# Two layer norms taken chunk by chunk at the ends of a graph network with LSTMs, with new written-out orders

## The chip, the cores and the metric

The kernel runs on one core of a Trainium2 chip. The metric is device time in microseconds (us) of one launch. TensorE (PE) multiplies matrices into PSUM, VectorE (DVE), ScalarE (ACT) and GpSimd (POOL) work on tiles of 128 partitions, and SyncE (SP) issues the DMAs. Each engine takes its own instructions strictly in order. A semaphore is the only thing that makes one engine wait for another.

## The reference

```python
x = layernorm(x + gnn0(x, adj))        # x: 128 batches x 128 nodes x 128 features
x = layernorm(x + gnn1(x, adj))
# gnn0: normalized adjacency, linear to 256, batch norm over all rows, relu, linear to 128, batch norm
# gnn1: h = relu(adj @ (x @ Wg0 + bg0)); h = relu(adj @ (h @ Wg1 + bg1))
for p in 1..4:                         # LSTM over windows of p steps of h, for each node position
    last = lstm_last(Wih[p], Whh[p], h cut into windows of p)
    h[last position of each window] = last
```

Both layer norms are over the 128 features, with no scale or shift of their own: per batch and node a mean and a variance, then (x - mean) / sqrt(var + eps).

## The kernel before

**Stages.** The first network's batch norms need all rows, so a first stage goes over the whole input in 32 chunks of 4 batches (512 columns) and leaves its result in SBUF. From there on the kernel works in 8 groups of 16 batches; a group is 4 chunks of 4 batches.

**A group's steps.** The *w* steps make the first layer norm's input: `yT` scales a chunk, `norm1` transposes it on PE (L666), `sum1` adds x (L1037), `stats1` takes the statistics of each batch (L961), and `moments1` turns them into mean and variance in stages a, b, c on DVE (L971 to L981), d on POOL (a power of -1/2, L1112), e on DVE (the shift, L983). `apply1` scales and shifts the four batches of a chunk, one instruction a batch, on DVE (L990) or ACT (L803). The *x* steps are the graph layers (`agg1`, `lin1`, `lin2`, `agg2`; `Lagg1`, `Llin1`, `Llin2` make the low halves of f16 pairs on DVE, L862, L1061) and the LSTMs of window 1 and 2. The *y* steps are the LSTMs of window 3 and 4, and the second norm: `norm2`, `sum2` (L1075), `stats2`, `moments2`, `apply2` (ACT L811, DVE L990), after which SP stores the chunk (L508).

**LSTM names.** `input.psc` and `hidden.psc` are the products of window p, step s, part c; `gates`, `c1` or `ig`, `fc` and `cell`, `tanh`, `h`, `hi` and `lo` (the f16 pair of h, `lo` at L1031 on DVE or L1128 on POOL) follow. The products of a step wait for `hi` and `lo` of the step before, and those of the next window for `lo` of the last one. A "+" marks units of the last group that run beside those of the group before it.

**Three threads at once.** Norm 1 of group g+1, the *x* work of group g and the *y* work of group g-1 run interleaved, so the second norm of a group falls at the end of the loop's round. The order of each engine's work is written out by hand in strings: `PE_FIRST`, `PE_LOOP`, `PE_LAST` and the same for ACT, DVE and POOL. FIRST runs once (norm 1 of groups 0 and 1 and the *x* work of group 0), LOOP six times, LAST once (*x* work of group 7, *y* work of groups 6 and 7). The table `AWAY` says which steps leave DVE: "a" for ACT, "p" for POOL.

**Moments by halves.** The moments of norm 1 and norm 2 are made for 8 batches (two chunks) at once, in every group: `some = slice(h * HALF, (h + 1) * HALF)`. A chunk's `apply` waits until the moments of its half are done. In the first group nothing else can run before the first `agg1`, and in the last group nothing follows the second norm but the stores. SP's queue is in order too: `store(GROUPS - 2)` and `store(GROUPS - 1)`, four stores of 256 KB each, are its last work.

Of the kernel before, what the change touches and what calls it, by code (L numbers as in the profile page):

```python
# [92 lines left out]
def gate_no(u, q):  # L93
# [21 lines left out]
    agg2.0 lin2.2 agg2.1 lin2.3 input.321 agg2.2 agg2.3 hidden.321 input.110 input.111 input.112 input.330
    hidden.330 input.113 input.210 input.331 hidden.331 input.211 input.220 input.410 hidden.220 input.411
    input.221 hidden.221 input.420 hidden.420 input.310+ input.421 hidden.421 input.311+ input.320+ hidden.320+
    input.430 hidden.430 input.321+ hidden.321+ input.431 hidden.431 input.330+ hidden.330+ input.331+ hidden.331+
    input.440 hidden.440 input.410+ input.441 input.411+ hidden.441 input.420+ hidden.420+ norm2.0 input.421+
# [1061 lines left out]
```

## Time and profile before

| | us |
|---|---|
| median of 3 runs | 773.71 (772.61 to 775.87) |
| the profiled execution's own time | 773.39 |
| its span in the profile | 771.6 |
| launch time outside the span | 1.8 |

The profile is of one execution. A row of a timeline gives start, length (first start to last end of the instructions merged in it), engine, source line, operation, tiles and count; the bracket is the engine's idle time before it and what ended that. Two neighbouring instructions of one engine overlap by some hundredths of a us, so that a group's length divided by its count is what one more of them costs. A row of a stretch gives its start and end, its length, the busy us (and instructions) of PE, PEld (PE's weight loads), DVE, ACT and POOL, then the granted share of TensorE's clock, the DMA engines' busy share and GB/s.

### The profile page before, as it was taken

How to read it: one execution, taken by the hardware profiler on the slowest of the kernel's cores; microseconds unless marked ns; L12 is line 12 of the kernel's file. 1: busy time of each engine (PE TensorE's matmuls, PEld its weight loads, DVE VectorE, ACT ScalarE, POOL GpSimd, SP SyncE). 2: the span in 40 equal slices, each digit the busy share in tenths (PEclk: the TensorE clock that was granted, in tenths of full speed). 3: DMA queues.
4: the chain of work that ended last, by engine and by line, in shares of the span. 5: the costliest groups of instructions: out<-in, count | busy, mean ns of one | idle time of the engine just before them, and what ended most of it. 6: DMA issues, size and time to landing. Idle time of an engine off the chain costs nothing.

```text
span 771.6 us, 15048 instructions
## 1 busy us (share of the span) xinstructions
PE 736.1 (95%) x5415; PEld 490.1 (64%) x5415; DVE 686.2 (89%) x1750; ACT 659.7 (85%) x1374; POOL 178.4 (23%) x151
## 2 busy tenths in 40 slices
PE   8999999788999999999999999999999999999992
PEld 7665444354677667756766686668656866656782
DVE  3999988689799999999999999999999999888698
ACT  4999799279789988989898989888988898798785
POOL 3654000111302330233024201411241133100123
PEclk9999999999999999999999999999999999999997
DMA  7442000110100030003000300020002000000002
GB/s 256 135 132 65 1 1 0 55 56 1 55 1 1 1 110 2 2 1 110 2 1 1 110 1 2 14 97 1 1 15 96 3 1 29 28 1 1 1 2 109
DMA packets 16057, 28.97 MB, mean 38 GB/s; under 512 B 2288, under 2 KB 3440, under 8 KB 15728
## 3 DMA queue, kind: packets, MB, share of 16 engines
q1 hardware_dynamic: 15984, 28.02, 11.1%
q8 instruction: 43, 0.70, 0.4%
q14 instruction: 30, 0.25, 0.1%
HBM read 19.62 MB, written 8.39 MB: 36 GB/s over the span
## 4 chain that ended last, share of the span: by engine, by line
PE 51%; DVE 23%; ACT 20%; issue 4%; POOL 1%; DVEq 0%; ACTq 0%; POOLq 0%
PE ps L523 49%; ACT gbuf_x L777 5%; ACT gbuf_y L777 5%; DVE z L990 3%; ACT z L777 3%; DVE lst_y L961 3%; ACT gbuf_x L790 2%; DVE z L1075 2%; PE ps L666 2%; ACT z L803 1%; DVE cell_x L1015 1%; DVE gbuf_x L1009 1%; DVE gbuf_x L1022 1%; DVE gbuf_x L1004 1%; ACT z L790 1%
## 5 line engine op out<-in xcount | busy, mean ns | idle before, releaser
L523 PE MATMUL ps<-z,W 128*128 128x256 f16 (+2 forms) x1872 | 310.0, 317 | 6.5 <-DVE z L1031 6.1
L523 PEld LDWEIGHTS ps<-z,W 128*128 128x128 f16 x1872 | 178.5, 98 | 110.1 <-DVE z L1031 9.0
L777 ACT ACTIVATE gbuf_x<-ps,gbias 128x512 f32<-128x512 f32 (+2 forms) x194 | 119.3, 668 | 4.3 <-PE ps L523 4.2
L777 ACT ACTIVATE gbuf_y<-ps,gbias 128x256 f32<-128x256 f32 (+1 forms) x252 | 114.2, 501 | 8.4 <-PE ps L523 8.3
L523 PE MATMUL ps<-hst_y,W 128*128 128x256 f16 (+1 forms) x840 | 114.5, 286 | 0.0
L777 ACT ACTIVATE z<-ps,gbias 128x336 f32<-128x336 f32 (+2 forms) x178 | 91.7, 577 | 11.6 <-PE ps L523 11.3
L523 PEld LDWEIGHTS ps<-hst_y,W 128*128 128x128 f16 x840 | 81.7, 98 | 21.1 <-DVE hst_y L1031 0.5
L1112 POOL TENSOR_TENSOR lmv_x<-lmv_x,minus_half 128x8 f32<-128x8 f32 x16 | 29.8, 1862 | 173.2 <-DVE lmv_x L981 173.2
L523 PE MATMUL ps<-hst_x,W 128*128 128x512 f16 (+2 forms) x312 | 60.8, 343 | 0.3 <-DVE hst_x L1031 0.2
L523 PE MATMUL ps<-z,hst_x 128*128 128x512 f32 x128 | 55.2, 593 | 1.1 <-ACT z L757 1.1
L862 DVE SCALAR_TENSOR_TENSOR z<-ps,z 128x512 f16<-128x512 f32 x64 | 43.2, 685 | 12.5 <-ACT z L820 7.1
L523 PE MATMUL ps<-gbuf_y,hst_x 128*128 128x512 f16 x219 | 52.5, 379 | 1.2 <-DVE gbuf_y L862 1.2
L757 ACT ACTIVATE z<-z,bn 128x512 f32<-128x512 f32 x64 | 48.1, 798 | 4.4 <-DVE bn L905 4.4
L790 ACT ACTIVATE gbuf_x<-cell_x 128x512 f32<-128x512 f32 (+2 forms) x57 | 34.9, 612 | 14.3 <-DVE cell_x L1015 13.3
L523 PEld LDWEIGHTS ps<-hst_x,W 128*128 128x128 f16 x312 | 30.2, 98 | 26.3 <-DVE hst_x L1031 1.0
L1022 DVE SCALAR_TENSOR_TENSOR gbuf_x<-gbuf_x 128x512 f32<-128x512 f32 (+2 forms) x57 | 37.6, 659 | 9.6 <-ACT gbuf_x L790 7.6
L523 PEld LDWEIGHTS ps<-z,hst_x 128*128 128x128 f32 x128 | 24.2, 190 | 31.7 <-issue 27.1
L1100 POOL TENSOR_TENSOR gbuf_y<-gbuf_y 128x512 f16<-128x512 f32 x32 | 37.0, 1158 | 28.5 <-ACT gbuf_y L725 28.5
L878 DVE BATCH_NORM_STATS2 hst_y<-z 128x6 f32<-128x512 f32 x64 | 40.8, 680 | 0.2 <-ACT z L735 0.2
L790 ACT ACTIVATE gbuf_y<-cell_y 128x256 f32<-128x256 f32 (+1 forms) x70 | 32.1, 459 | 9.7 <-DVE cell_y L999 6.5
L1112 POOL TENSOR_TENSOR lmv_y<-lmv_y,minus_half 128x8 f32<-128x8 f32 x16 | 28.6, 1790 | 45.0 <-DVE lmv_y L981 45.0
L523 PE MATMUL ps<-adj_t,z 128*128 128x128 f32 x256 | 32.4, 280 | 3.5 <-ACT gbuf_x L777 2.0
(160 smaller groups left out, 1411.3 us busy)
## 6 DMA issues: line engine op xcount, KB each, us to landing
gbuf_y<-in_xn_dram SPq DMA_DIRECT2D x32, 256.0 KB, 2.7
z<-in_xn_dram SPq DMA_DIRECT2D x32, 256.0 KB, 3.5
out_dram<-z SPq DMA_DIRECT2D x32, 256.0 KB, 2.0
gbuf_x<-in_WihT_dram SPq DMA_DIRECT2D x1, 1024.0 KB, 5.1
gbuf_x<-in_WhhT_dram SPq DMA_DIRECT2D x1, 1024.0 KB, 7.3
hst_x<-in_W1T_dram SPq DMA_DIRECT2D x1, 128.0 KB, 2.2
hst_x<-in_W2T_dram SPq DMA_DIRECT2D x1, 128.0 KB, 2.9
wg<-in_Wg_dram SPq DMA_DIRECT2D x2, 64.0 KB, 2.5
```

What stands on the lines that cost most here:

```text
L523: return pe.matmul(o, w, m, start=start, stop=stop, skip_group_check=True)
L666: last = pe.transpose(o[:, b * P:(b + 1) * P], yT[:, j % 2, b * P:(b + 1) * P], ident)
L757: a(z[:, h, cols(k)], z[:, h, cols(k)], ACT.Relu, bias=bn1[:, 3, h:h + 1], scale=bn1[:, 2, h:h + 1]).then_inc(r_act, 1)
L777: a(gate_buf(u, q), gate_bank(g, u, q), ACT.Tanh if q == "g" else ACT.Sigmoid, bias=gbias[:, at:at + 1], scale=scale).then_inc(g_a[t], 1)
L790: a(gate_buf(j, "i"), cell[t][:, j.c % 2, 0:j.n], ACT.Tanh).then_inc(tc_a[t], 1)
L862: return v.scalar_tensor_tensor(out=o, in0=full, scalar=scale, in1=high, op0=ALU.mult, op1=ALU.subtract)
L878: last = v.bn_stats(stats1[:, h, k, :], z[:, h, cols(k)])
L961: last = v.bn_stats(lst[t][:, j * CB + b, :], y[:, b * P:(b + 1) * P])
L990: last = v.tensor_scalar(o[:, at], y[:, at], lmv[t][:, g % 2, 5, k:k + 1], lmv[t][:, g % 2, 6, k:k + 1], ALU.mult, ALU.add)
L1022: v.scalar_tensor_tensor(out=gate_buf(u, "g"), in0=gate_buf(u, "o"), scalar=HS, in1=gate_buf(u, "i"), op0=ALU.mult, op1=ALU.mult).then_inc ...
L1100: gp.tensor_tensor(xp[:, k % 2, 1, :], x_ring[:, k % UNROLL, :], xp[:, k % 2, 0, :], ALU.subtract).then_inc(xl_p, 1)
L1112: gp.tensor_tensor(lmv[t][:, g % 2, 5, some], lmv[t][:, g % 2, 4, some], minus_half[:], ALU.pow).then_inc(rs_p[t], 1)
```

## The change

Norm 1 of group 0 (steps marked "-") and norm 2 of group 7 ("+") make their moments for 4 batches (one chunk) at a time: four sets in place of two. There the applies work on two batches at a time (half a chunk, eight steps in place of four), and the last group's stores are of half a chunk (eight stores of 128 KB in place of four of 256 KB). Stage e gets a semaphore of its own and may stand later in DVE's order than the next set's stages. `yT.1-` moves to DVE. All orders are new, and so is the table `AWAY`, for the middle groups too. The amount of matrix work is the same.

```diff
 PE_LOOP = """
-    hidden.321 lin2.0 lin2.1 input.330 hidden.330 lin1.2 agg2.0 input.331 hidden.331 lin1.3 norm1.2 input.410
-    lin2.2 agg2.1 input.411 norm1.3 input.420 lin2.3 agg2.2 hidden.420 agg2.3 input.421 hidden.421 input.110
...
-    input.441 hidden.441 input.211 norm2.0 norm2.1 input.220 hidden.220 norm2.2 input.221 hidden.221 norm2.3"""
...
+    hidden.321 input.330 norm1.1 hidden.330 lin2.0 lin1.3 input.331 norm1.2 lin2.1 hidden.331 norm1.3 input.410
+    lin2.2 agg2.0 lin2.3 agg2.1 agg2.2 input.411 agg2.3 input.420 hidden.420 input.421 hidden.421 input.110
...
+    input.441 hidden.441 input.211 input.220 norm2.0 norm2.1 hidden.220 norm2.2 input.221 hidden.221 norm2.3"""
...
 ACT_FIRST = """
-    yT.0- yT.1- yT.2- yT.3- yT.0 apply1.1- yT.1 agg1.0 agg1.1 lin1.0 lin1.1 apply1.3- agg1.2 lin2.0 yT.2 agg1.3
+    yT.0- yT.2- yT.3- yT.0 apply1.0- apply1.1- apply1.3- agg1.0 yT.1 agg1.1 apply1.4- lin1.0 apply1.6- lin1.1
...
 ACT_LOOP = """
-    hi.113 gates.210.g tanh.440 gates.441.fi gates.210.o hi.440 gates.441.g tanh.210 gates.211.ig hi.210
-    gates.211.o gates.441.o tanh.441 hi.441 tanh.211 gates.220.figo apply1.3 tanh.220 gates.221.fig hi.220 apply2.0
-    gates.221.o tanh.221 apply2.1"""
+    hi.113 gates.210.go gates.441.fi tanh.210 gates.441.g tanh.440 gates.211.igo tanh.441 gates.441.o apply1.2
+    hi.441 tanh.211 gates.220.f hi.211 gates.220.igo apply1.3 tanh.220 gates.221.fig hi.220 apply2.0 gates.221.o
+    tanh.221 apply2.1"""
...
 ACT_LAST = """
+    gates.441+.fi hi.440+ gates.441+.go tanh.441+ hi.441+ apply2.0 apply2.1 apply2.0+ apply2.1+ apply2.2+ apply2.3+
+    apply2.4+ apply2.5+"""
...
 DVE_FIRST = """
-    sum1.0- sum1.1- stats1.0- stats1.1- moments1.0-.a moments1.0-.b moments1.0-.c sum1.2- stats1.2- moments1.0-.e
-    apply1.0- sum1.3- stats1.3- moments1.1-.a Lagg1.0 moments1.1-.b moments1.1-.c Lagg1.1 Llin1.0 moments1.1-.e
+    yT.1- sum1.0- sum1.1- stats1.0- moments1.0-.a moments1.0-.b moments1.0-.c stats1.1- sum1.2- moments1.1-.a
+    moments1.0-.e moments1.1-.b moments1.1-.c stats1.2- sum1.3- moments1.2-.a moments1.1-.e moments1.2-.b apply1.2-
+    moments1.2-.c stats1.3- Lagg1.0 moments1.3-.a moments1.2-.e moments1.3-.b moments1.3-.c Lagg1.1 apply1.5-
+    moments1.3-.e Llin1.0 apply1.7- Llin1.1 Lagg1.2 sum1.0 Lagg1.3 sum1.1 Llin1.2 stats1.0 Llin2.0 Llin2.1 sum1.2
...
 DVE_LOOP = """
-    cell.220 stats2.2 h.220 apply1.2 fc.221 moments2.0.e ig.221 sum2.3 stats2.3 cell.221 moments2.1.a moments2.1.b
+    fc.441 cell.440 ig.441 h.440 cell.441 h.210 hi.440 hi.210 lo.440 moments1.1.e c1.211 lo.210 h.441 sum2.0
+    stats2.0 h.211 sum2.1 stats2.1 lo.211 moments2.0.a ig.220 moments2.0.b cell.220 sum2.2 moments2.0.c stats2.2
+    h.220 fc.221 moments2.0.e ig.221 sum2.3 stats2.3 cell.221 moments2.1.a moments2.1.b moments2.1.c h.221 hi.221
...
 DVE_LAST = """
-    moments2.0+.c sum2.3+ stats2.2+ stats2.3+ moments2.0+.e moments2.1+.a moments2.1+.b moments2.1+.c apply2.2
-    apply2.3 moments2.1+.e apply2.2+ apply2.3+"""
+    stats2.3+ h.440+ moments2.1.a fc.441+ moments2.1.b lo.440+ ig.441+ moments2.1.c moments2.0.e cell.441+ sum2.0+
+    h.441+ stats2.0+ sum2.1+ moments2.0+.a stats2.1+ moments2.0+.b sum2.2+ moments2.0+.c moments2.1+.a stats2.2+
+    moments2.1+.b sum2.3+ moments2.1+.c moments2.2+.a moments2.1.e moments2.0+.e moments2.2+.b stats2.3+
+    moments2.2+.c moments2.3+.a moments2.3+.b moments2.1+.e moments2.3+.c apply2.2 moments2.2+.e apply2.3
+    moments2.3+.e apply2.6+ apply2.7+"""
...
 POOL_LOOP = """
-    c1.311 fc.320 moments1.0.d lo.420 c1.110 lo.430 fc.441 moments1.1.d lo.210 lo.441 moments2.0.d lo.220
-    moments2.1.d"""
+    c1.311 fc.320 lo.311 fc.321 lo.331 c1.411 moments1.0.d c1.110 fc.440 moments1.1.d lo.441 fc.220 moments2.0.d
+    lo.220 moments2.1.d"""
...
 AWAY = {
-    "c1": {"p": {"110", "311", "311+"}},
-    "fc": {"p": {"320", "320+", "321+", "440+", "441"}},
-    "hi": {"a": {"113", "210", "220", "320", "321", "321+", "330+", "331", "411+", "420+", "421", "421+", "430", "431", "431+", "440", "441", "441+"}},
-    "lo": {"p": {"210", "220", "420", "420+", "421+", "430", "441", "441+"}},
+    "c1": {"p": {"110", "311", "411"}},
+    "fc": {"p": {"220", "320", "320+", "321", "321+", "330+", "440"}},
+    "hi": {"a": {"112", "113", "211", "220", "310+", "320", "320+", "330", "330+", "331", "331+", "410", "421", "421+", "430+", "431+", "440+", "441", "441+"}},
+    "lo": {"p": {"220", "311", "320+", "331", "430+", "431+", "441", "441+"}},
...
-    "apply1": {"a": {1, 3}},
-    "apply2": {"a": {0, 1}},
+    "apply1": {"a": {"0-", "1-", 2, 3, "3-", "4-", "6-"}},
+    "apply2": {"a": {0, "0+", 1, "1+", "2+", "3+", "4+", "5+"}},
...
+        def by_chunk(t, g):
+            return g == (0 if t == "x" else GROUPS - 1)
...
+        def moment_rows(t, g, h):
+            n = CB if by_chunk(t, g) else HALF
+            return slice(h * n, (h + 1) * n)
...
+        def rows(t, g, i):
+            n = CB // 2 if by_chunk(t, g) else CB
+            return i * n, n
...
             def store(g):
                 for j in range(GCH):
-                    sp.wait_ge(*chunk_done("apply2", o_s, g, j))
-                    sp.dma_start(out[:, g * GC + j * CH:g * GC + (j + 1) * CH], x1[:, g % 3, cols(j)]).then_inc(stored[j], 16)
+                    w = CH // (2 if late(g) else 1)
+                    for i, (s, n) in enumerate(apply_done("apply2", o_s, g, j)):
+                        sp.wait_ge(s, n)
+                        at = j * CH + i * w
+                        sp.dma_start(out[:, g * GC + at:g * GC + at + w], x1[:, g % 3, at:at + w]).then_inc(stored[j], 16)
...
+            def shifts(t, g, h, e_s):
+                some = moment_rows(t, g, h)
+                dve.wait_ge(rs_p[t], moments_before(t, g) + h + 1)
+                v.tensor_tensor(lmv[t][:, g % 2, 6, some], lmv[t][:, g % 2, 2, some], lmv[t][:, g % 2, 5, some],
+                                ALU.mult).then_inc(e_s, 1)
```

`agg1` of group 0 and the loads of group 1 wait for both halves of a chunk (`apply_done`).

## Rows read from the trace of the kernel before

**Rows 1.** Busy us by engine: a middle group, LAST until 740, the end
```profile
360.60:435.20 74.60, 73.75 (x576) 51.35 (x574) 70.05 (x189) 67.10 (x149) 17.99 (x13) 1.00 0.09 31
...
659.00:740.00 81.00, 81.00 (x619) 55.86 (x618) 63.57 (x136) 69.72 (x155) 9.75 (x10) 1.00 0.01 1
740.00:771.60 31.60, 17.82 (x182) 15.12 (x180) 28.08 (x110) 19.69 (x52) 10.21 (x9) 0.84 0.18 67
```

**Rows 2.** PE's waits from 211 to 660 us: total us, times, longest
```profile
PE ps L523 <- DVE z L1031: 4.2, 6, 0.7
```

**Rows 3.** Timeline of the first group's norm 1 and first agg1
```profile
142.69 5.53 PE L523 MATMUL ps<-W 128*128 128x512 f16 x17 [4.12 <-DVE W L862]
...
148.69 1.29 DVE L1037 TENSOR_TENSOR z<-ps,z 128x512 f32<-128x512 f32 x2 [6.05 <-PE ps L666]
...
149.90 1.64 DVE L961 BATCH_NORM_STATS2 lst_x<-z 128x6 f32<-128x128 f32 x8
...
152.39 1.64 POOL L1112 TENSOR_TENSOR lmv_x<-lmv_x,minus_half 128x8 f32<-128x8 f32 x1 [10.55 <-DVE lmv_x L981]
...
154.27 1.65 ACT L803 ACTIVATE z<-z,lmv_x 128x128 f32<-128x128 f32 x4 [3.20 <-DVE lmv_x L983]
...
155.44 2.05 PE L523 MATMUL ps<-adj_t,z 128*128 128x128 f32 x16 [0.63 <-DVE z L990]
...
161.69 1.16 PE L523 MATMUL ps<-adj_t,z 128*128 128x128 f32 x8 [0.57 <-DVE z L990]
```

**Rows 4.** POOL's power, ns min/median/max: on 8 columns; on 1 and 2
```profile
L1112 POOL TENSOR_TENSOR lmv_y<-lmv_y,minus_half x16: 1635/1667/2019, 269.7 to 764.4; 128x8 f32<-128x8 f32 x16
...
L1104 POOL TENSOR_TENSOR bn<-bn,minus_half x2: 555/632/710, 81.1 to 141.3; 128x2 f32<-128x2 f32 x1, 128x1 f32<-128x1 f32 x1
```

**Rows 5.** Busy us by engine from the first agg1 to the last wait of FIRST
```profile
155.40:186.70 31.30, 26.64 (x210) 16.83 (x211) 27.20 (x67) 25.42 (x45) 4.66 (x3) 1.00 0.11 34
```

**Rows 6.** Timeline of PE: that last wait of FIRST
```profile
186.68 0.38 PE L523 MATMUL ps<-z,W 128*128 128x512 f16 x1 [1.93 <-DVE z L1031]
```

**Rows 7.** Timeline at the end of a middle group's round
```profile
347.24 1.11 DVE L990 TENSOR_SCALAR z<-z,lmv_x 128x128 f32<-128x128 f32 x4
...
354.50 3.15 PE L523 MATMUL ps<-z,W 128*128 128x336 f16 x21 [0.72 <-DVE z L1031]
```

**Rows 8.** Busy us by engine in the middle and at the end of a round
```profile
390.50:408.50 18.00, 18.00 (x130) 12.47 (x129) 16.87 (x45) 18.00 (x42) 2.83 (x2) 1.00 0.01 1
408.50:429.10 20.60, 19.82 (x134) 12.37 (x133) 19.60 (x58) 17.76 (x38) 10.41 (x7) 1.00 0.04 14
```

**Rows 9.** Groups by form: a DVE product of 256 columns, POOL's lo of 256
```profile
L1009 DVE TENSOR_TENSOR gbuf_y<-gbuf_y 128x256 f32<-128x256 f32 x4 | 1.7, 419 | 0.3 <-ACT gbuf_y L777 0.3
...
L1128 POOL TENSOR_TENSOR hst_y<-gbuf_y,hst_y 128x256 f16<-128x256 f32 x7 | 9.4, 1336 | 46.0 <-ACT hst_y L817 46.0
...
L1128 POOL TENSOR_TENSOR z<-gbuf_y,z 128x256 f16<-128x256 f32 x7 | 4.7, 672 | 10.3 <-ACT z L817 10.3
```

**Rows 10.** Timeline of the end on DVE: first sums of group 7, last applies
```profile
756.92 1.29 DVE L1075 TENSOR_TENSOR z<-ps,z 128x512 f32<-128x512 f32 x2
...
766.44 2.14 DVE L990 TENSOR_SCALAR z<-z,lmv_y 128x128 f32<-128x128 f32 x8
```

**Rows 11.** Timeline of SP: two neighbouring issues of stores, and the last one
```profile
766.73 0.43 SPq L508 DMA_DIRECT2D out_dram<-z  x1
...
767.21 0.45 SPq L508 DMA_DIRECT2D out_dram<-z  x1
...
768.61 0.33 SPq L508 DMA_DIRECT2D out_dram<-z  x1
```

**Rows 12.** Stretches after the last issue: DMA share and GB/s stand last
```profile
769.00:769.50 0.50, 0.00 (x0) 0.00 (x0) 0.00 (x0) 0.00 (x0) 0.00 (x0) 0.50 1.02 377
...
770.50:771.00 0.50, 0.00 (x0) 0.00 (x0) 0.00 (x0) 0.00 (x0) 0.00 (x0) 0.50 0.27 98
```

**Rows 13.** The page's DMA issues: KB each, median us to landing
```profile
out_dram<-z SPq DMA_DIRECT2D x32, 256.0 KB, 2.0
```

More of the change, by code:

```diff
@@ L103 @@
 PE_FIRST = """
-    norm1.0- norm1.1- norm1.2- norm1.3- warm.9 warm.9 agg1.0 agg1.1 lin1.0 lin1.1 norm1.0 agg1.2 lin2.0 agg1.3
-    norm1.1 agg2.0 lin1.2 lin2.1 input.110 agg2.1 norm1.2 lin1.3 lin2.2 norm1.3 input.111 lin2.3 agg2.2 agg2.3
+    norm1.0- norm1.1- norm1.2- norm1.3- warm.9 warm.9 agg1.0 agg1.1 lin1.0 lin1.1 agg1.2 norm1.0 agg1.3 norm1.1
+    lin1.2 lin2.0 lin2.1 norm1.2 lin1.3 agg2.0 agg2.1 lin2.2 norm1.3 input.110 agg2.2 lin2.3 input.111 agg2.3
     input.112 input.113 input.210 input.211 input.220 hidden.220 input.221 hidden.221"""
@@ L115 @@
[L115 to L119, printed above, removed]
@@ new lines @@
+    agg1.0 agg1.1 agg1.2 input.310 agg1.3 input.311 input.320 lin1.0 lin1.1 lin1.2 lin2.0 lin2.1 hidden.320 lin1.3
+    lin2.2 agg2.0 lin2.3 input.321 agg2.1 agg2.2 agg2.3 hidden.321 input.110 input.111 input.112 input.330
+    input.113 hidden.330 input.210 input.331 hidden.331 input.211 input.220 hidden.220 input.410 input.221
+    input.411 hidden.221 input.420 hidden.420 input.310+ input.421 hidden.421 input.311+ input.320+ hidden.320+
+    input.321+ input.430 hidden.321+ hidden.430 input.330+ hidden.330+ input.431 hidden.431 input.331+ hidden.331+
@@ new lines @@
+    input.440 hidden.440 input.410+ input.441 hidden.441 input.411+ input.420+ hidden.420+ input.421+ hidden.421+
+    norm2.0 input.430+ hidden.430+ norm2.1 input.431+ hidden.431+ norm2.2 norm2.3 input.440+ hidden.440+ input.441+
+    hidden.441+ norm2.0+ norm2.1+ norm2.2+ norm2.3+"""
+ACT_FIRST = """
+    yT.0- yT.2- yT.3- yT.0 apply1.0- apply1.1- apply1.3- agg1.0 yT.1 agg1.1 apply1.4- lin1.0 apply1.6- lin1.1
+    agg1.2 agg1.3 yT.2 lin1.2 lin2.0 lin2.1 yT.3 lin1.3 agg2.0 lin2.2 gates.110.i agg2.1 gates.110.go agg2.2 lin2.3
+    tanh.110 gates.111.igo agg2.3 tanh.111 gates.112.igo gates.113.ig tanh.112 gates.113.o tanh.113 hi.112 hi.113
+    gates.210.igo gates.211.ig tanh.210 gates.211.o tanh.211 apply1.2 gates.220.fig hi.211 gates.220.o apply1.3
+    tanh.220 gates.221.figo hi.220 tanh.221"""
@@ L414, in before, with moments_before, moments_no, shifts_no @@
             return (X_LAST if u.thread == "x" else Y_UNITS)[u.k - 1]
-        STAGES = "abce"
+        STAGES = "abc"
         LAST_STAGE = len(STAGES)
-        def moments_no(g, h, stage):
-            return g * (2 * LAST_STAGE) + (LAST_STAGE * h + stage)
+        def by_chunk(t, g):
+            return g == (0 if t == "x" else GROUPS - 1)
+        def moments_before(t, g):
+            return 2 * g + (2 if t == "x" and g > 0 else 0)
+        def moments_no(t, g, h, stage):
+            return (moments_before(t, g) + h) * LAST_STAGE + stage
+        def shifts_no(t, g, j):
+            return moments_before(t, g) + (j if by_chunk(t, g) else j // 2) + 1
+        APPLY = {"apply1": "x", "apply2": "y"}
+        HALF_CHUNKS = {"x": [f"{i}-" for i in range(2 * GCH)], "y": [f"{i}+" for i in range(2 * GCH)]}
+        def apply_done(kind, sems, g, j):
+            t = APPLY[kind]
+            usual, halves = list(range(GCH)), HALF_CHUNKS[t]
+            for i in ((2 * j, 2 * j + 1) if by_chunk(t, g) else (j,)):
+                so_far = (halves if t == "x" and g > 0 else []) + usual * (g - 1 if t == "x" and g > 0 else g)
+                so_far += (halves if by_chunk(t, g) else usual)[:i + 1]
+                e = chunk_engine(kind, so_far[-1])
+                yield sems[e], sum(chunk_engine(kind, w) == e for w in so_far)
         def cols(j):
@@ L516, in _ @@
             for j in range(GCH):
[L517 removed]
+                sp.wait_ge(stored[j], 16 * (GROUPS + 2))
         @block.tensor
@@ L1040, in turn_c @@
                     elif kind == "moments1":
-                        moments("x", g, j, some, st_d, mv_d)
+                        if some == "e":
+                            shifts("x", g, j, mve_d)
+                        else:
+                            moments("x", g, j, some, st_d, mv_d)
                     elif kind == "apply1":
```

188 lines of the change are left out of this document (93 added, 95 removed), and 2 rows, old and new, of the table AWAY.

## The prediction

> **What bounds the kernel now.** I read the busy times by stretch first, then PE's waits, then the timelines at the three places where PE is not busy: the first norm, the seam between two groups, the end. In a middle group PE is busy 73.75 of 74.60 us, DVE 70.05, ACT 67.10 [rows 1]: PE sets the pace, with two engines close behind. Between 211 and 660 us PE waits long enough to be listed for one thing only, a low half made on DVE, six times, 4.2 us in all [rows 2]; it is `input.311` waiting for `lo.221`, 0.72 us at each seam [rows 7]. So the middle can give at most 0.85 us a group. In LAST, PE is busy 81.00 of 81.00 us until 740; after that DVE is the bound, busy 28.08 of 31.60 [rows 1], and its last apply starts at 766.44 and takes 2.14, to 768.58 [rows 10]: from 740 to there DVE is idle for only 28.58 - 28.08 = 0.50 us. In the first group PE waits for norm 1: `agg1.0` starts at 155.44, `agg1.2` at 161.69 [rows 3], and from 155.4 to 186.7 PE is idle 31.30 - 26.64 = 4.66 us [rows 5], 1.93 of them in one wait for `lo` before `input.211` [rows 6].
>
> **The first norm.** Nothing moves before 148.69: PE is in the 17 warm-up products until 148.2, and only then transposes [rows 3]. `yT.1-` on DVE falls into DVE's 6.05 us of idleness ahead of the first sum: free. Unit prices from [rows 3]: a sum 0.65, a chunk's statistics 0.82, an apply of one batch 0.41 on ACT; on DVE 1.11 / 4 = 0.28 [rows 7]. Stages a to c of one set fill the time from the end of the statistics, 151.54, to 152.39: 0.85; stage e the time from the power's end, 154.03, to 154.27: 0.24. The power on 4 columns is not in the trace; 1 column takes 0.56, 2 take 0.71, 8 at least 1.64 [rows 4], so it lies between 0.71 and 1.64, and the line through these gives 1.0.
>
> Chunk 0 now: two sums to 149.9, statistics to 150.7, a to c to 151.5, power to 152.5. DVE meanwhile does statistics, sum and stage a of others until 153.1; e to 153.3; four batches on ACT to 154.95. `agg1.0` starts 0.4 earlier. Chunk 1 gets its e after another chunk's statistics and sum, near 155.2, and its half on ACT ends by 156.1, when PE has just finished `agg1.0`. Chunk 2 gains more: its c comes near 156, its e near 157.7, and its halves are scaled by 159.3, while PE is in `lin1.0` and `lin1.1` until about 159.8; `agg1.2` starts there, 1.9 earlier than at 161.69. Two sets more cost DVE 2 x (0.85 + 0.24) = 2.2 at most; it scales 6 batches in place of 8, which returns 0.56; the rest hides under the waits of PE that go. If DVE had no such holes the 1.6 would come back late in `Llin` and `agg2`. Of PE's 4.66 idle us I leave the last wait (1.7, since `input.112` to `input.211` stand in the same order and `tanh`, `h`, `hi`, `lo` of unit 113 follow each other as before) and 1.2 of the others: 1.8 won after `agg1.0`, and 0.4 before it. **Front: -2.2.** Its ends are +0.5 (DVE late, nothing won) and -4.5 (0.4 and nearly all of the 4.66).
>
> **The middle groups.** From DVE to POOL go `c1.411`, `fc.220`, `fc.321`, `lo.311`, `lo.331`; back come `lo.210`, `lo.420`, `lo.430` (`fc.440` and `fc.441` change places, the `hi`s nearly cancel). At 0.42 for 256 columns [rows 9], 0.65 for 512 [rows 3] and some 0.5 for 336 between them, DVE loses 0.42 + 0.65 + 0.5 + 1.0 - 1.49 = 1.1 a group. At the seam the DVE chain to `lo.221` held `apply1.2`, 1.11 us [rows 7]; it now runs on ACT ahead of `hi.441`. The wait of 0.72 is shorter than this, so it goes: 6 x 0.72 = -4.3. What is late next: `lo.331`, on POOL 0.67 to 1.34 for 256 columns [rows 9] where DVE takes 0.42, so 0.25 to 0.9 later, ahead of `input.411`. Behind it on POOL wait `c1.411` and the power of norm 1; behind `input.411` all of PE. PE has `agg2.0`, `lin2.3` and `agg2.2` more to do before it, which hides the lower price and most of the upper one; I take 0.3 a round, +1.8. **Middle: -2.5**, ends -4.3 (no new wait) and +9.9 (second rival).
>
> The trace has PE busy in 73.75 of 74.60 us, and its weight loads in 51.35 [rows 1]. The Trainium skill (Perfetto Trace Analysis, "Identifying the Most-Contended Engine") says that the share of time with matmuls in flight is no good measure of how near TensorE is to its limit, and that the share of weight loads is a better one. By that PE has slack here, and a lighter DVE would show in the time; that is the third rival.
>
> **The end.** From `sum2.0+` at 756.92 to 768.58 [rows 10] DVE works without a pause. Of this four applies go to ACT, 4 x 0.27 = 1.07, and two sets of moments come, 2.2 as a chain, half of that where other work stands between the stages, as it does in the new order: 1.1. DVE's end stays. `hi.430+`, `hi.440+`, `lo.430+` and `lo.431+` leave DVE before it, `fc.440+`, `lo.420+` and `lo.421+` come: from 740 on some 0.5 less. ACT's four more batches, 1.65, run beside DVE.
>
> The stores are the other side. SP takes them in order, and group 6's last chunk, `apply2.3`, stands on DVE 1.3 us before the end (its own successor e and two halves, 0.24 + 1.07). Then eight issues follow where there were four. Two neighbours start 766.73 and 767.21, 0.48 apart, of which 0.43 is the issue itself; the last one took 0.33 [rows 11]. So the last issue starts 8 x 0.48 - 1.3 = 2.5 after DVE's end (1.7 at 0.38 each) where it started at once, 768.61. Some comes back: now the DMA engines are still full at 769.5 and done in 770.5 to 771.0 [rows 12], 2.0 after the last issue, and the span ends 1.0 later; half a chunk, issued without a queue ahead of it, moves in 0.35 us at 377 GB/s, and a store lands 2.0 us after its issue [rows 13] with its last 0.35 gone: 0.5 to 1.0 less. Net +0.7 to +2.0; I take +1.3, and with DVE's 0.5 **end: +0.8** (ends -0.8 and +2.5).
>
> The rows price an issue at 0.38 to 0.48, more than the 0.35 that its 128 KB take. The Trainium skill (DMA: Bandwidth & Descriptors, "Issuing engines are not separate DMA queues") calls the sequencer's time to start a DMA usually small beside the DMA itself. By the page the eight issues would add about nothing and the sum would be 768.2; by the row it is the sum below.
>
> **Sum.** 773.39 (span 771.6 and 1.8 around it) - 2.2 - 2.5 + 0.8 = **769.5**. The profiled execution lies 0.3 below the median of the runs, 773.71, which is less than their scatter. A change of 0.5%, 3.9 us, is about what a measurement of this kernel can tell from none; that line is 769.84.
>
> **The rivals.**
> *The middle gives nothing* (chance 0.22). The wait at the seam goes, and `lo.331`, `c1.411` or a gate on ACT takes its place at the same price. For it: PE has 0.85 us of slack a group and PE, DVE and ACT are each over 89% busy [rows 1], so a moved step meets a queue. Against: DVE, whose `lo` is the one listed wait, gets lighter. Time: 773.39 - 2.2 + 0.8 = 772.0.
> *Slower: ACT becomes the bound at the seam* (0.13). `apply1.1` stood in the stretch where ACT has no idle time at all; `apply1.2` and `apply1.3`, 4 x 0.41 = 1.65 us each, now both stand in the last 20.6 us of the round, where ACT is busy 17.76 [rows 8]. If its 2.84 idle us lie behind `tanh.211`, then `gates.220` and `gates.221`, which free the banks for `input.221` and `agg1.3`, come up to 1.65 later in six rounds, 9.9. At two thirds of that: 772.0 + 6.6 = 778.6. It decides from (2.2 - 0.8) / 6 = 0.23 us a round upward. Against: the middle stretch gets lighter by the same 1.65, so ACT arrives earlier.
> *DVE and not PE is the bound* (0.10). Then the 1.1 us a group show as well: 769.5 - 6 x 1.1 = 763. For it: 70.05 of 74.60 busy; against: 18.00 of 18.00 for PE in the middle [rows 8], with DVE idle there.
> The forecast has 0.55, its own range 766.5 to 772.
>
> **How the numbers follow.** Faster: 0.36 of the forecast's 0.55, as its lower ends reach farther, and 0.10 of the last rival: 0.46. Slower, over 777.6: 0.12 with the second rival and its neighbours. Same: the rest, 0.42. The range leaves out the worst of the second rival and the best of the third: 764.5 to 776.0.
>
> **What would show it.** `agg1.2` near 159.8; the power on 4 columns near 1.0; PE's wait before `input.311` gone and none over 0.3 before `input.411`; eight issues 0.4 to 0.5 apart behind DVE's end and the last landing some 1.3 later against DVE's end. A round over 74.9 us, or one under 73.7, would prove the middle wrong.

## The result and the profile after

The kernel after takes 766.20 us (median of 7 runs, 765.67 to 770.10), the kernel before in the same comparison 773.66 (7 runs, 772.21 to 775.87). The ratio (which is not the quotient of the two medians) is 0.9915, with a 95% interval from 0.9889 to 0.9940: some 6.6 us faster, between 4.6 and 8.6. The forecast was 769.5 with a range from 764.5 to 776.0. The profiled execution of after took 766.13, its span is 764.4; what follows divides up this span and that of before, 771.6.

Executions of one kernel differ by some 4 us before the first aggregation (last section), and a median of six runs moves with their mix. So the effect of an experiment is read in the trace, from the start of `agg1.0` of group 0 to the end of the span: 616.16 before, 609.60 after (609.18 in a second profile of after). Ratios stand beside it.

Where the 7.24 us of span went, stage by stage (starts of the named instructions in both traces):

| stage | before | after | change | forecast |
|---|---|---|---|---|
| start to `agg1.0` of group 0 | 155.44 | 154.80 | -0.65 | -0.4 |
| from there to `agg1.0` of group 1 | 44.03 | 40.63 | -3.39 | -1.8 |
| six rounds, to `agg1.0` of group 7 | 448.35 | 443.50 | -4.85 | -2.5 |
| from there to `sum2.0+` | 109.10 | 109.29 | +0.18 | -0.5 |
| `sum2.0+` to VectorE's end | 11.66 | 11.21 | -0.45 | 0 |
| VectorE's end to the end of the span | 3.01 | 4.92 | +1.91 | +1.3 |

The second profile of after has 108.98 in the fourth row, so the +0.18 there is no difference that can be told from none.

The first norm, the answer to [rows 3, 6]: a timeline of after (start, duration, engine, line, operation, and in brackets the idle time before it with what ended it).

```profile
142.56 5.53 PE L566 MATMUL ps<-W 128*128 128x512 f16 x17 [4.12 <-DVE W L909]
...
151.45 1.01 POOL L1173 TENSOR_TENSOR lmv_x<-lmv_x,minus_half 128x4 f32<-128x4 f32 x1 [9.74 <-DVE lmv_x L1026]
...
154.80 2.35 PE L566 MATMUL ps<-adj_t,z 128*128 128x128 f32 x16
...
159.44 1.05 PE L566 MATMUL ps<-adj_t,z 128*128 128x128 f32 x8
...
160.76 1.06 PE L566 MATMUL ps<-adj_t,z 128*128 128x128 f32 x8
...
183.13 4.69 PE L566 MATMUL ps<-z,W 128*128 128x512 f16 x21 [1.50 <-DVE z L1082]
```

None of the three rows of aggregations has a bracket any more: PE arrives last. `agg1.2` starts at 159.44, where 159.8 was forecast. The power of four columns takes 1.01, as the line through the neighbours of [rows 4] had it.

The middle, the answer to [rows 1, 2, 7]: busy time by engine in one round (start:end, length, then PE, weight loads, DVE, ACT, POOL); PE's waits from 211 to 660 us; the product that waits at the seam.

```profile
342.81:416.82 74.01, 73.61 (x577) 51.24 (x576) 69.64 (x188) 67.13 (x147) 17.84 (x15) 1.00 0.09 30
```
```profile
PE ps L566 <- DVE z L1082: 1.9, 6, 0.3
```
```profile
274.19 3.15 PE L566 MATMUL ps<-z,W 128*128 128x336 f16 x21 [0.33 <-DVE z L1082]
```

PE is now busy in 73.61 of 74.01 us. Rounds two to six are alike within 0.04 (74.01 to 74.05); before they were 74.60 to 74.64, and two of them 75.56 and 75.58. In those two another wait had stood, in the same answer for before from which [rows 2] shows one line only; the prediction says that nothing else was listed, and that is wrong (two single waits of 0.3 and 0.2, in LAST, stand there too):

```profile
PE ps L523 <- ACT gbuf_x L777: 2.0, 2, 1.0
```
```profile
276.75 1.16 PE L523 MATMUL ps<-adj_t,z 128*128 128x128 f32 x8 [1.03 <-ACT gbuf_x L777]
```

The second line is `agg1.3` of group 2, in before, waiting for ScalarE's last gate of the round. After has no such wait.

Why in two rounds only? At every seam of before the shift `moments2.0.e` on DVE starts within 0.02 us of `lo.220` on POOL. At the start of round two, and of round three:

```profile
273.26 1.16 POOL L1128 TENSOR_TENSOR z<-gbuf_x,z 128x512 f16<-128x512 f32 x1 [1.50 <-ACT z L817]
273.27 1.17 DVE L983 TENSOR_TENSOR lmv_y<-lmv_y 128x8 f32<-128x8 f32 x1
```
```profile
348.86 1.80 POOL L1128 TENSOR_TENSOR z<-gbuf_x,z 128x512 f16<-128x512 f32 x1 [1.50 <-ACT z L817]
348.87 0.16 DVE L983 TENSOR_TENSOR lmv_y<-lmv_y 128x8 f32<-128x8 f32 x1
```

One of the two holds up the other. In four of six seams the shift takes its usual 0.16 and `lo.220` 1.80 in place of 1.16; in the two others the shift takes 1.17 and ends with `lo.220`, 1.0 later, and `apply2.0`, `gates.221.o` and `agg1.3` behind it are 1.0 later too. The kernel has no semaphore between these two steps, so it is not true here that only a semaphore makes one engine wait for another. Which of them goes first was settled by less than 0.02 us: luck, as far as this one profile of before shows. In after no shift meets a `lo` on POOL, and none takes over 0.17.

The end, the answer to [rows 10, 11]: the first sum of the last group and the last applies on DVE, and SP's issues.

```profile
748.22 0.69 DVE L1134 TENSOR_TENSOR z<-ps,z 128x512 f32<-128x512 f32 x1
...
758.31 1.11 DVE L1041 TENSOR_SCALAR z<-z,lmv_y 128x128 f32<-128x128 f32 x4
```
```profile
759.09 0.46 SPq L551 DMA_DIRECT2D out_dram<-z  x1
```
```profile
761.56 0.94 SPq L551 DMA_DIRECT2D out_dram<-z  x2
```

DVE is done at 759.42, and SP goes on issuing until 762.50.

### The profile page after: what moved, and what is told of

Its sections match the earlier page's. It is cut to its first block, busy times and chain, and to the rows that moved or that the text cites. A ratio compares the mean times of both kernels' runs of the same rounds, so it can differ in the third digit from the quotient of the medians.

```text
span 764.4 us, 15089 instructions
## 1 busy us (share of the span) xinstructions
PE 734.5 (96%) x5415; PEld 489.4 (64%) x5415; DVE 679.9 (89%) x1759; ACT 662.1 (87%) x1375; POOL 181.1 (24%) x169
## 4 chain that ended last, share of the span: by engine, by line
PE 68%; DVE 21%; ACT 7%; issue 3%; POOL 0%; DVEq 0%; ACTq 0%; POOLq 0%
PE ps L566 66%; DVE lst_y L1008 3%; DVE z L1134 2%; ACT gbuf_y L824 2%; DVE gbuf_x L1073 2%; DVE z L1041 2%; PE ps L712 2%; ACT gbuf_x L824 2%; DVE cell_x L1066 1%; DVE z L1082 1%; DVE hst_x L1082 1%; ACT gbuf_x L837 1%; ACT z L864 1%; DVE gbuf_x L1060 1%; DVE gbuf_x L1055 1%
## 5 line engine op out<-in xcount | busy, mean ns | idle before, releaser
L824 ACT ACTIVATE z<-ps,gbias 128x336 f32<-128x336 f32 (+2 forms) x178 | 86.6, 563 | 2.5 <-PE ps L566 2.3
L1073 DVE SCALAR_TENSOR_TENSOR z<-z 128x256 f32<-128x256 f32 (+2 forms) x49 | 32.3, 658 | 12.0 <-ACT z L837 11.7
L1173 POOL TENSOR_TENSOR lmv_x<-lmv_x,minus_half 128x8 f32<-128x8 f32 (+1 forms) x18 | 28.9, 1607 | 44.5 <-DVE lmv_x L1026 44.5
L1073 DVE SCALAR_TENSOR_TENSOR gbuf_y<-gbuf_y 128x256 f32<-128x256 f32 (+1 forms) x70 | 31.7, 453 | 6.3 <-ACT gbuf_y L837 5.7
L841 ACT ACTIVATE yT<-z,bn 128x512 f32<-128x512 f32 x31 | 25.8, 836 | 12.4 <-DVE bn L952 6.9
```

The costliest lines, as they stand in the source:

```text
L824: a(gate_buf(u, q), gate_bank(g, u, q), ACT.Tanh if q == "g" else ACT.Sigmoid, bias=gbias[:, at:at + 1], scale=scale).then_inc(g_a[t], 1)
L841: a(yT[:, j % 2, :], z[:, 0, g * GC + j * CH:g * GC + (j + 1) * CH], ACT.Identity, bias=bn2[:, 3, 0:1], scale=bn2[:, 2, 0:1]).then_inc(yT_ ...
L1073: v.scalar_tensor_tensor(out=gate_buf(u, "g"), in0=gate_buf(u, "o"), scalar=HS, in1=gate_buf(u, "i"), op0=ALU.mult, op1=ALU.mult).then_inc ...
L1173: gp.tensor_tensor(lmv[t][:, g % 2, 5, some], lmv[t][:, g % 2, 4, some], minus_half[:, 0:some.stop - some.start], ALU.pow).then_inc(rs_p[t ...
```

## Experiments

**The first norm alone.** The kernel after, with this undone (and with the order of the steps of this norm as before):

```
-            return g == (0 if t == "x" else GROUPS - 1)
+            return t == "y" and g == GROUPS - 1
...
-    "apply1": {"a": {"0-", "1-", 2, 3, "3-", "4-", "6-"}},
+    "apply1": {"a": {"1-", 2, 3, "3-"}},
```

> The kernel after, with only the norm of group 0 computed by halves of two chunks again; the orders behind it and everything else stay as after. Theory: working chunk by chunk is worth what the prediction gave it, 2.2 us, and the rest of the 4.0 us that the front became shorter comes from the new order of the aggregations behind it. Then agg1.2 of group 0 starts near 161.7 again (159.4 after), the first aggregation of group 1 starts near 197.6 instead of 195.4, and the time is 768.4. Rival 1: the chunks bring all of it: 770.2. Rival 2: the new order alone brings all, and what chunk 2 gains is waited for later anyway: 766.2 within 0.4.

Ratio to before 0.9956 (0.9938 to 0.9974), median 769.84 of 12. The front took 42.34 instead of 40.63. PE's timeline:

```profile
162.32 1.16 PE L565 MATMUL ps<-adj_t,z 128*128 128x128 f32 x8 [1.45 <-DVE z L1040]
```

Counted from `agg1.0` (156.08), `agg1.2` starts at 6.24, as in before (6.25) and not as in after (4.64). The median lies between the theory's 768.4 and the first rival's 770.2, so the trace has to decide. The chunks are worth 1.71 behind `agg1.0`, and 0.51 ahead of it (12.24 us from the warm-up products to `agg1.0` in after, 12.75 in before; this run's own 13.42 holds a warm-up of 6.20 instead of 5.53, in a stretch with a granted clock of 0.85 where after had 0.91): 2.2 together, the theory's figure. The other 1.68 of the front came with the rest of the change behind it (the order, and the steps that changed engine; these two were not run apart): `agg1.3` to the next `agg1.0` takes 34.67 here and in after, 35.90 in before, and `agg1.0` to `agg1.3` 7.67 here and 8.13 in before.

**The last norm alone.** The kernel after, with the last group by halves again and stored in four whole chunks:

```
-            return g == (0 if t == "x" else GROUPS - 1)
+            return t == "x" and g == 0
...
-    "apply2": {"a": {0, "0+", 1, "1+", "2+", "3+", "4+", "5+"}},
+    "apply2": {"a": {0, 1}},
```

> The kernel after, with only the norm of the last group (and its stores) by halves and whole chunks again, in the order of the kernel before from sum2.0+ on. Theory: chunk by chunk wins about 0.3 us up to the end of VectorE and loses 1.9 behind it in the queue of stores, so undoing it gives 764.6 (766.2 minus 1.6), with VectorE's end 0.3 later and 3.0 us from there to the end of the span instead of 4.9. Rival: the stores only hide behind a shorter chain; without it the power of eight columns (1.67 us before) and two chunks' statistics stand ahead of the last apply, VectorE ends about 1.5 to 2 later, and the time is the same as after or up to 767.5.

Median 767.12 of 6, ratio 0.9903 (0.9874 to 0.9933), not to be told from after's (764.6 was expected, but its profiled execution came to `agg1.0` only at 158.94). In the trace 608.16 from `agg1.0`, 1.2 under the mean of after's two. DVE's last apply and SP's last issue:

```profile
761.97 2.14 DVE L1039 TENSOR_SCALAR z<-z,lmv_y 128x128 f32<-128x128 f32 x8
```
```profile
764.13 0.33 SPq L549 DMA_DIRECT2D out_dram<-z  x1
```

The store is issued as DVE ends, and the span ends 3.0 later. From `sum2.0+` to DVE's end it takes 11.98, so the chunks do win 0.77 there, where 0.3 was expected; the stores cost 1.9. This part of the change is a loss as it stands.

**The exchange at the seam, alone, in the kernel before** (from group 2 on):

```
     (ACT_LOOP)
-    gates.110.i apply1.1 tanh.421 ... tanh.441 hi.441
+    gates.110.i tanh.421 ... tanh.441 apply1.2 hi.441
     (DVE_LOOP)
-    fc.430 c1.111 cell.430 ... h.220 apply1.2 fc.221
+    fc.430 apply1.1 c1.111 cell.430 ... h.220 fc.221
```

> The kernel before, with one thing changed: from group 2 on apply1.1 runs on VectorE in the middle of the round and apply1.2 on ScalarE ahead of hi.441, so VectorE no longer does apply1.2 between h.220 and fc.221. Theory: this exchange is what shortened the middle. Then the wait ahead of input.311 shrinks from 0.72 to 0.3 or less in six rounds and the two waits of 1.0 us for ScalarE's gates are gone: 4.4 us less, 769.3 (773.66 minus 4.4). Rival 1: the exchange takes only the wait ahead of input.311: 771.2. Rival 2: the middle gained from the other engine split and the orders; in the old orders apply1.2 on ScalarE stands ahead of the gates of 220 and holds them up by its 1.6 us: 773.7 or more, up to 778.

Ratio 0.9999 (0.9981 to 1.0017). PE's waits from 211 to 690 us:

```profile
PE ps L529 <- ACT z L783: 3.2, 6, 0.5
PE ps L529 <- DVE z L1037: 2.9, 6, 0.5
```

The seam's wait fell from 0.72 to 0.48 (0.3 or less was expected) and ScalarE's 1.0 us are gone: without `apply1.2` ahead of it the shift `moments2.0.e` no longer meets `lo.220`. But a new wait came in every round: `c1.111` stands behind `apply1.1` on DVE and is 1.0 later, `tanh.111` 0.6, and the gates behind that free PE's banks late. The rounds sum to 447.09, 1.3 less than before. So it stood to be seen whether that was only my place for `apply1.1`:

```
-    fc.430 apply1.1 c1.111 cell.430 lo.110
+    fc.430 c1.111 cell.430 lo.110 apply1.1
```

> The kernel before with the exchange alone (which gave 0.9999 of before), and apply1.1 on VectorE behind cell.430 and lo.110 instead of ahead of c1.111. Theory: the exchange frees the seam as forecast, and the new wait of 0.53 us per round before input.112 came only from c1.111 standing behind apply1.1; with it gone the round is 74.1 to 74.2 and the time 770.5 to 771. Rival: in the order of before, VectorE has no room for 1.1 us anywhere in the middle of the round; the wait appears at another unit and the time stays at 773.5 or above.

```profile
PE ps L529 <- DVE z L1037: 3.0, 6, 0.5
```

It was: only the seam's wait is left, rounds are 74.41 to 74.42, and from `agg1.0` to the end it takes 613.03, 3.1 less than before, of which 2.6 in the six rounds. The new wait did come from that place alone, as the theory had it. Its size was not met: rounds of 74.1 to 74.2 were expected, and the seam's wait stayed at 0.5. Of the 2.6, 2.0 are the two waits in which the shift met `lo.220`. The ratio, 0.9992 (0.9978 to 1.0006), can't show any of it.

**The exchange undone in the kernel after.** The same steps put back, first with `apply1.1` on ScalarE ahead of `gates.421.o`, then behind `tanh.421`:

```
-    gates.110.i gates.421.o tanh.421 gates.110.g
+    gates.110.i apply1.1 gates.421.o tanh.421 gates.110.g    (first)
+    gates.110.i gates.421.o tanh.421 apply1.1 gates.110.g    (second)
```

> The kernel after, with the same exchange undone from group 2 on: apply1.1 on ScalarE behind gates.110.i, apply1.2 on VectorE between h.220 and fc.221. Theory (the exchange is the cause): the round goes from 74.02 to 74.4 to 74.7 and the wait ahead of input.311 is 0.7 or more again, so 2.4 to 4.4 us come back: 768.6 to 770.6. Rival (the orders and the split around it are the cause): 766.2 within 0.5.

> As the exchange undone before (787.2), with apply1.1 on ScalarE behind gates.421.o and tanh.421 instead of ahead of them. Theory: a third of the 21 us came from that place alone (a wait of 1.1 us per round for gates of thread y), the rest from apply1.2 in VectorE's way at the seam (1.4 for ScalarE's gates and 0.7 ahead of input.311 per round): 778 to 781. Rival 1: the place was all of it and the seam by itself costs what it did in the kernel before, 0.7 to 1.0 per round: 769 to 772. Rival 2: apply1.1 on ScalarE is in the way wherever it stands: 785 or more.

787.22 us (ratio 1.0174, 1.0147 to 1.0201) and 782.16 (1.0134, 1.0112 to 1.0155); from `agg1.0` 630.71 and 625.02. The first was far outside both of its theories, and a quarter of it was the place. The second is a little over its theory's 778 to 781. PE's waits from 211 to 690 us in the second, and the chain at one seam:

```profile
PE ps L571 <- ACT gbuf_x L829: 6.7, 5, 1.4
PE ps L571 <- DVE z L1087: 5.6, 6, 2.0
PE ps L571 <- ACT z L829: 3.0, 6, 0.5
```
```profile
268.59 1.11 DVE L1046 TENSOR_SCALAR z<-z,lmv_x 128x128 f32<-128x128 f32 x4
...
269.73 1.59 POOL L1194 TENSOR_TENSOR z<-gbuf_x,z 128x512 f16<-128x512 f32 x1 [0.77 <-ACT z L869]
270.21 1.14 DVE L1038 TENSOR_TENSOR lmv_y<-lmv_y 128x8 f32<-128x8 f32 x1
271.39 1.65 ACT L863 ACTIVATE z<-z,lmv_y 128x128 f32<-128x128 f32 x4 [1.73 <-DVE lmv_y L1038]
272.94 0.66 ACT L829 ACTIVATE gbuf_x<-ps,gbias 128x512 f32<-128x512 f32 x1
...
273.66 1.16 PE L571 MATMUL ps<-adj_t,z 128*128 128x128 f32 x8 [1.37 <-ACT gbuf_x L829]
```

This is the mechanism that the prediction had overlooked. `apply1.2` on DVE pushes back `moments2.0.e`, here to 0.48 behind the start of `lo.220` on POOL, and the shift takes 1.14 in place of 0.16, until `lo.220` ends; `apply2.0` waits for it at the head of ScalarE's queue; `gates.221.o` is next in that queue, and `agg1.3` waits for its bank. Before this came out at 1.0 us in two rounds of six; with the order of after and `apply1.2` on DVE the two steps meet at all six seams. Some 1.0 of the 1.37 is this meeting (1.14 - 0.16, an estimate; no run takes it out alone).

**GpSimd's new steps back on VectorE.** The kernel after with

```
-    "c1": {"p": {"110", "311", "411"}},
+    "c1": {"p": {"110", "311"}},
...
-    "lo": {"p": {"220", "311", "320+", "331", "430+", "431+", "441", "441+"}},
+    "lo": {"p": {"220", "311", "320+", "430+", "431+", "441", "441+"}},
```

> The kernel after, with lo.331 and c1.411 back on VectorE (0.50 + 0.42 us more of its time in each of seven groups) instead of GpSimd. Theory: the prediction's price for the move, a wait of 0.3 us per round before input.411, does not exist, since the products of input.411 start 2.5 us behind the end of lo.331 (302.78 and 300.30 in the second round), and PE, busy 73.62 of 74.02 us, is the bound: rounds of 74.0 within 0.2. Rival 1 (the prediction): the move costs 0.3 a round, so undoing it wins 1.8. Rival 2 (VectorE is the bound): undoing it costs 0.9 a round, 5 to 6 us in all.

One figure in the text above is from the wrong row: 302.78 is `input.420`; `input.411` starts at 301.13, so the margin is 0.83 us and not 2.5. Ratio 0.9950 (0.9930 to 0.9971), median 770.53 of 12; 612.56 from `agg1.0`, 3.2 over after. None of the three was right: rounds are 74.33 to 74.39, 0.33 longer, where 0, -0.3 or +0.9 were expected. The list of waits does not show it (2.0 us in six; after 1.9). It stands inside a group of products, `hidden.420`, in this kernel and in after:

```profile
306.68 1.78 PE L566 MATMUL ps<-hst_y,W 128*128 128x256 f16 x12
```
```profile
304.09 1.47 PE L566 MATMUL ps<-hst_y,W 128*128 128x256 f16 x12
```

Its third product, which starts at 307.19, needs `lo.410`, on DVE until 307.14 (306.72 + 0.42; in after until 303.78, before the group starts) with `lo.331` and `c1.411` in DVE's queue ahead of it. So the move wins 2.0 us in the six rounds, where the prediction charged 1.8 for it. The other 1.2 us came in the last group, where PE waits once, at 695.59, for 1.06 us for ScalarE's gates; after has no such wait there.

**The stores.** Twelve issues of after, made eight with whole chunks in the old order; or the same twelve in order of readiness:

```
-            store(GROUPS - 2)
-            store(GROUPS - 1)
+            for g, j, halves in [(6, 0, [0]), (6, 1, [0]), (7, 0, [0]), (7, 0, [1]), (7, 1, [0]), (6, 2, [0]),
+                                 (7, 1, [1]), (6, 3, [0]), (7, 2, [0]), (7, 2, [1]), (7, 3, [0]), (7, 3, [1])]:
+                store_some(g, j, halves)
```

> The kernel after, with the last group stored in four whole chunks instead of eight halves, in the old order behind 6.2 and 6.3. Theory: four issues fewer at 0.49 are 1.95 less behind the wait for 6.3, and the last store, of 256 KB, lands 0.65 later after its issue (2.98 in the kernel before, 2.3 after): 1.3 us less, VectorE's end to span end 3.6 instead of 4.9. Rival: only the order counts (putting them in order of readiness gave 1.9), as the four whole ones still stand behind 6.3: less than 0.5.

> The kernel after, with the last twelve stores issued in the order in which their data come ready: 7.0 in two halves, the first half of 7.1, then 6.2, the second half of 7.1, 6.3, and the halves of 7.2 and 7.3. Nothing else changes on any engine. Theory: what lies behind VectorE's end (4.9 us after, 3.0 before) is SyncE's queue, in which eight issues 0.49 apart stand behind the wait for 6.3; with four of them done before 6.3 is ready the last issue comes at about 760.3 on the profile's clock of after instead of 762.05, VectorE's end to the end of the span is 3.2, and the time is 764.5 (766.2 minus 1.7). Rival: the issues cost little beside the transfers, which end when they end: 766.2 within 0.4.

SP's last issues, and DVE's last apply, whole chunks first:

```profile
761.90 0.51 SPq L550 DMA_DIRECT2D out_dram<-z  x1
```
```profile
760.10 1.12 DVE L1040 TENSOR_SCALAR z<-z,lmv_y 128x128 f32<-128x128 f32 x4
```
```profile
763.57 0.93 SPq L564 DMA_DIRECT2D out_dram<-z  x2
```
```profile
762.16 1.12 DVE L1050 TENSOR_SCALAR z<-z,lmv_y 128x128 f32<-128x128 f32 x4
```

Whole chunks: DVE's end (761.22) to the span's end (765.3) 4.0 where after has 4.9, and 608.42 from `agg1.0`: 0.9 won behind DVE's end, 1.0 in all (expected 1.3; median 765.44, ratio 0.9884, 0.9855 to 0.9914). By readiness: 763.28 to 766.4, 3.1, and 607.69: 1.7 won, as expected (median 766.23, ratio 0.9919, 0.9899 to 0.9940, which does not resolve it). Both the number of issues and the wait for 6.3 at the head of the queue cost.

**A better end.** The stores in order of readiness, `apply2.3` of group 6 on ScalarE behind `apply2.1`, its shift `moments2.1.e` earlier on DVE:

```
     (ACT_LAST)
-    apply2.0 apply2.1 apply2.0+
+    apply2.0 apply2.1 apply2.3 apply2.0+
     (DVE_LAST)
-    apply2.2 moments2.2+.e apply2.3 moments2.3+.e apply2.6+ apply2.7+
+    apply2.2 moments2.2+.e moments2.3+.e apply2.6+ apply2.7+
```

> The kernel after, with the stores in order of readiness (7.0 and 7.3 whole), and apply2.3 of group 6 on ScalarE, in the 1.7 us in which it waits behind apply2.1, instead of on VectorE ahead of the last applies. Theory: VectorE is busy without a gap from sum2.0+ to its end, so 1.1 us less of work lets it end 0.7 earlier (then the power of chunk 3, at 757.5, is last), and the issues follow at once: DVE end to span end 3.0, 763.6 (766.2 minus 2.6). Rival: ScalarE becomes the last engine, because its eight batches before the halves end later than the shifts that it waits for: its end goes from 759.2 to 759.5 or later and the time is that of the stores' order alone, 764.5.

> The kernel after once more, beside the others of this call on the same chip, since executions of one kernel differ by 4 us in the time up to the first aggregation (154.7 to 158.9 in the profiles so far) and the medians of six runs move with it. From agg1.0 of group 0 to the end of the span: 609.6, as in its first profile, within 0.5.

> The rearranged end once more beside the kernel after. Theory: 2.8 us less from agg1.0 of group 0 to the end of the span, as in its first profile (606.8 against 609.6), and the fastest runs of the two as far apart: 763.2 against 765.7. Rival: the first profile was a lucky one, and the two agree within 1 us.

From the second profile:

```profile
757.57 0.16 DVE L1047 TENSOR_TENSOR lmv_y<-lmv_y 128x4 f32<-128x4 f32 x1 [0.32 <-POOL lmv_y L1187]
757.77 1.12 DVE L1055 TENSOR_SCALAR z<-z,lmv_y 128x128 f32<-128x128 f32 x4
```
```profile
759.39 0.46 SPq L569 DMA_DIRECT2D out_dram<-z  x1
```

DVE ends 10.6 behind `sum2.0+` (748.26 to 758.89; after 11.2), now held up by the power of chunk 3; the last issue is done 0.96 behind that, and the span ends 3.1 behind DVE. From `agg1.0`: 606.78 and 607.16 in two profiles, against 609.60 and 609.18 for after: 2.4 less. The second comparison has 763.79 (763.57 to 765.62, 6 runs; ratio to before 0.9865, 0.9836 to 0.9894) beside 769.10 for after (765.56 to 770.33, 8 runs; 0.9927, 0.9900 to 0.9954); part of these 5.3 is the mix of executions, and in the first comparison (766.34, ratio 0.9914, 0.9889 to 0.9939) it hid the gain. The fastest runs of the second comparison are 763.57 and 765.56, 2.0 apart, which is in line with the traces. By the traces, and by the second comparison, this version beats both kernels.

## Why the prediction was right, and where it was not

The sign and the range were right, and each part had the forecast sign, but the size was too small by 3.4 us (766.13 against 769.5), and one term had the wrong sign. That the middle came no farther off is in part luck: its largest term was too large by 2.3, and two waits that it had overlooked gave 2.0.

*Front, -2.2 forecast, -4.0 measured.* The terms that the prediction worked out are the chunks' and they hold: 0.4 ahead of `agg1.0` (0.51), `agg1.2` at 159.8 (159.44), 2.2 in all (2.2 by the first experiment). What was left out is the order behind it. "I leave the last wait" was nearly true (1.93 became 1.50, with 0.38 at 179.53). But PE's listed waits behind `agg1.0` fell from 4.58 (0.52, 0.46, 0.57, 0.35, 0.75, 1.93) to 2.26 (0.20, 0.18, 0.38, 1.50), and PE's busy time from there to the next `agg1.0` from 39.26 to 38.23, so there had been waits inside groups as well (the products are the same). The step "1.2 of the others" priced the chunks and left the rest of the change out; that is worth 1.7. A slip besides: the prediction leaves 1.7 for the last wait, where its row has 1.93; with that its own sum gives 1.5 and not 1.8.

*Middle, -2.5 forecast, -4.85 measured.* Three terms failed. The seam's wait went from 0.72 to 0.33 and not to nothing, since `lo.221` on DVE is still what `input.311` waits for, and only five of the six seams lie in the six rounds (the sixth, from 0.56 to 0.31, is in LAST): -2.0 instead of -4.3. The two waits of 1.0 for ScalarE's gates went as well, -2.0 that the prediction did not see though the list had it. They were there because a shift met `lo.220` in two rounds. The price of 0.3 a round for `lo.331` on GpSimd was wrong in sign: no wait stands before `input.411`, and with the two steps on DVE the new order would be 0.33 a round slower at `hidden.420`. Against before, the six rounds make -2.0, -2.0, -0.75 of PE's busy time (442.20 to 441.45 for the same products, so waits inside groups; which ones is not shown) and -0.1 of shorter gaps. What each edit is worth depends on the others: the exchange alone wins 2.6 in the six rounds of the old order, and undone in the new order it costs 13.7 there.

The three rivals on the middle: "gives nothing" was not seen in after, but the exchange alone came near it at the first place tried. "ScalarE becomes the bound at the seam" did not come; `apply1.2` and `apply1.3` both stand there, and no product waits for ScalarE's gates. "VectorE and not PE is the bound" was not seen either: 0.92 us of DVE's work, put back, cost 0.33 of the round and not 0.9, and this came at one place, where the two steps stood ahead of `lo.410`. PE is busy in all but 0.40 us of a round. The Trainium skill (Perfetto Trace Analysis, "Identifying the Most-Contended Engine") would rather have weight loads as the measure, and these are 51.24 of 74.01; here the rounds came down to within 0.40 of PE's busy time and no run has rounds more than some hundredths shorter, so as far as these runs go it was the busy time of matmuls that told how much was left to win.

*End, +0.8 forecast, +1.64 measured* (the last three lines of the table). DVE's relief of 0.5 ahead of `sum2.0+` did not show (+0.18, and -0.13 in the second profile): the last seam's wait is 0.25 shorter, but ahead of `norm2.0+` PE now waits 0.96 for `lo` where it waited 0.44. DVE's 11.66 became 11.21 instead of staying (-0.45), and the stores cost 1.91, inside the +0.7 to +2.0 but near its upper end. The mechanism was the one forecast: eight issues 0.49 apart behind the wait for group 6's last chunk. The last one starts 2.6 behind DVE's end, where the prediction had 2.5 for issues 0.48 apart and 1.7 for 0.38, and took a value between the two. The Trainium skill (DMA: Bandwidth & Descriptors, "Issuing engines are not separate DMA queues") says that the sequencer's time to start a DMA is usually small beside the DMA itself. For these stores it was not: each issue took 0.45, and 128 KB move in 0.35 at the 377 GB/s of [rows 12] (an estimate). The order alone was worth 1.7 and the number alone 1.0.

That the front and the middle gave more than forecast comes from one habit: each gain was bounded by one wait that had been picked out, and the list has only waits of some length between groups of instructions. What stood inside a group, or in two rounds of six, was not in the sum. The seam's own term erred the other way, since a wait was taken to go whole once a longer step left the chain ahead of it.

## What to carry to other kernels

An exchange of two steps between engines, and the order around it, have to be priced together: here the same exchange won 3.1 or 1.3 us, and undone in another order it cost 15.6 or 21.3, according to what stood behind the moved step in its queue, and to whether a narrow step on DVE then met a wide one on POOL. So look at the lengths of the narrow steps too, not only at the waits. Where an output is stored in smaller pieces, put the issues in the order in which the data come ready and count them, since one that waits at the head of the queue holds up all the others. Read the whole list of waits, the lines that occur in a few rounds too.

## What was not expected of the hardware

*VectorE and GpSimd hold each other up without a semaphore.* The shift of 128x8 on DVE takes 0.15 to 0.17 us where it meets no `lo` on POOL. In 14 places (two in before, six in each run with the exchange undone) where it waits out `lo.220` on POOL, it takes 1.13 to 1.17 and ends within 0.04 of `lo.220`; in four others it takes 0.16, and `lo.220` 1.79 to 1.80 in place of 1.16.

*The first 30 us set a 4 us spread.* Busy times by engine, the granted clock and the DMA share from 10 to 30 us, of after and of the run with the last norm by halves:

```profile
10.00:20.00 10.00, 8.33 (x84) 5.44 (x84) 4.97 (x11) 6.49 (x11) 3.66 (x4) 1.00 0.79 310
20.00:30.00 10.00, 10.00 (x91) 6.34 (x92) 9.73 (x16) 10.00 (x16) 6.10 (x6) 1.00 0.51 135
```
```profile
10.00:20.00 10.00, 6.72 (x66) 4.20 (x63) 3.27 (x5) 5.01 (x8) 2.94 (x3) 1.00 0.80 309
20.00:30.00 10.00, 9.41 (x71) 5.64 (x72) 7.54 (x12) 8.66 (x15) 5.12 (x5) 0.83 0.38 105
```

The program is the same there. In the second PE is busy for 6.72 us and not 8.33 from 10 to 20, with the DMA engines as busy in both, and behind that the granted clock is 0.83, so for part of the stretch it was at the lower of its two levels, 1.2 GHz. What holds PE up there is not shown. `agg1.0` starts at 158.94 and not 154.80. Over all profiles it starts between 154.5 and 158.9.

*A store's end.* From the end of the last issue to the end of the span it takes 1.85 or 1.86 us where the last store is half a chunk of 128 KB (seven profiles; 2.12 in the two of the better end, where the store before it is a whole chunk), and 2.64 to 2.84 where it is a whole one of 256 KB (five profiles).
